# A two-layer graph network on one core: the sums of layers 0 and 1 moved into the edge loops, every one-hot of an entry on VectorE

## The chip, the core and the metric

The kernel runs on one core of a Trainium2 chip. The metric is the time of the device in microseconds, the median of several executions. TensorE is called PE in the profile (its weight loads PEld), VectorE DVE, ScalarE ACT, GpSimd POOL and SyncE SP.

## What is computed

12500 nodes with 16 features, 400000 edges, sorted by `dst`. Two graph layers follow each other; the first consists of two convolutions, so that the kernel has three passes over all edges, called layers 0, 1 and 2.

```python
# layers 0 and 1 (edge_index = [src, dst]; sums by src)
w = relu(edge_attr @ w1 + b1) @ w2 + b2            # 320 weights of an edge
x = node_attr[dst]                                 # layer 0
msg = concat(einsum('ei,eij->ej', x, wa), einsum('ei,eij,ec->ejc', x, wb, sh1))
out = segment_sum(msg, src) / max(count(src), 1)   # 28 columns and the count
...                                                # norms; s0, v0 from out
msg = einsum('ei,eij->ej', s0[dst], wa) + einsum('eic,ec,eij->ej', v0[dst], sh1, wb)
node1 = segment_sum(msg, src) / max(count(src), 1) # layer 1, 16 columns
x = layernorm(x + norm(node1))
# layer 2 (sums by dst)
msg = einsum('ei,eio->eo', x[src], W_rel[edge_type]) * e
x = layernorm(x + segment_sum(msg, dst))
```

## The kernel before

**Groups, turns, slots.** A group is 640 edges, 5 tiles of 128 (`G` = 5, `GE` = 640), and there are 625 groups (`NG`). Every engine has a queue of its own, written by `pipelined` (L76): it takes a list of steps with lags and goes through slots; in slot n it does, in the order of the list, each step for group n - lag. Five slots are one turn of the loop (`U` = 5, 125 turns), and buffers exist five times. Nothing else sets the order: an engine takes its queue as it stands and waits at each step for counts of semaphores (`need`).

**Layers 0 and 1** have two stages each.

`conv_pass` (L1010) makes messages. Edges are sorted by `dst`, so a group reads its node rows from a window of 128 nodes: SyncE loads edge features (in layer 1 the hidden values), targets and window (`load`, L1056); ScalarE makes a one-hot of the targets (`find_reads`: distance and reads), TensorE multiplies it with the window (`read_window`, L1127) and ScalarE takes the rows from PSUM (`take_rows`, L1197). TensorE makes the edge weights in two batches of 2 and 3 tiles (`weights_first`, `weights_second`, L1140); in layer 0 it also makes the hidden values (`hidden`, L1116), which ScalarE takes from PSUM (`relu`, L1190). VectorE multiplies weights by rows (`multiply_first`, `multiply_second`, L1271) and sums (`reduce`, L1288). The fp32 message is split into three bf16 parts: ScalarE makes the high part (`high`, L1204), VectorE subtracts (`without_high`, rest, L1302), ScalarE the middle (`middle`, L1209), VectorE subtracts (`without_middle`, low_rest, L1309), ScalarE the low part (`low`, L1214). GpSimd scatters the 5 tiles of payload to their places in `sorted`, a table in HBM in the order of 49 buckets of `src` (L1099). In layer 0 the place is found by counts in PSUM that run through all groups (`rank`, `pick_rank`, `place`). The directions of all edges lie in SBUF as `rhat`.

`bucket_pass` (L1352) then sums. An entry is 640 rows of `sorted` together with one bucket; there are 625 entries and 50 extra ones (`FIX`) for groups of rows in which a bucket begins. SyncE loads the rows (`got`), ScalarE makes code, VectorE four one-hots of 256 columns and ScalarE the fifth (`which`), TensorE sums by ten matmuls (L1408), VectorE adds the block to a column of the table that it reads from `entry_col` (L1429).

`node_stage` divides and normalizes. **Layer 2** (`edge_pass`) gathers rows of `src` on GpSimd (L709) and sums by `dst` in windows; its loop is not in the diff but for names.

The orders of layer 1 that the prediction needs are these lists of (lag, step):

```python
pe:  [(1, weights_first), (0, read_window), (1, weights_second)]
act: [(5, low), (4, high), (0, find_reads), (0, take_rows), (4, address), (4, middle)]
dve: [(0, along_products), (3, without_middle), (0, along_sums), (1, reduce),
      (0, multiply_first), (2, without_high), (0, multiply_second)]
```

## Time and profile before

| | |
|---|---|
| median of 3 executions | 14317.55 us (14317.32 to 14322.03) |
| the profiled execution | 14324.86 us, its span 14323.1 us |
| busy, share of the span | PE 69%, DVE 74%, ACT 48%, POOL 63% |
| edge loops of layers 0, 1, 2 | 3999, 3980, 3978 us |
| summing of layers 0, 1 | 977, 939 us |
| granted clock of TensorE, mean | 0.815 |

Busy time is the union of an engine's instructions, so that short instructions that overlap count less in it than their number times their mean. An average over the span mixes stages, and the loops have to be read one by one.

### The profile page before, as it was taken

What the parts mean: (1) busy time and instruction counts of PE and PEld (TensorE: products, weight loads), DVE (VectorE), ACT (ScalarE), POOL (GpSimd) and SP (SyncE); (2) the same over time, 40 slices, a digit from 0 to 9 for tenths busy, and PEclk for the clock granted to TensorE, in tenths of its full rate; (3) what the DMA queues carried; (4) which work ended last, traced back from release to release, by engine and by line L of the source; (5) the groups of instructions that cost most, each with busy time, mean ns of one, the idle gap of its engine ahead of it and who ended that gap; (6) DMA issues with size and microseconds to landing.
All of it is one profiled execution on the core that took longest, in us unless ns stands there. A gap on an engine that the chain in (4) does not pass through costs nothing. (4 is left out here: it accounts for less than half of the span.)

```text
span 14323.1 us, 300138 instructions
## 1 busy us (share of the span) xinstructions
PE 9932.2 (69%) x64617; PEld 5627.1 (39%) x64617; DVE 10557.3 (74%) x22678; ACT 6909.4 (48%) x19056; POOL 8993.1 (63%) x9389
## 2 busy tenths in 40 slices
PE   3877777777766657767677776634377777777776
PEld 1555555445444534444444444333233333333332
DVE  7888888888878876666666666677777777777776
ACT  1555555555547754444444444377533333333332
POOL 1777777777770007777777777700177777777775
PEclk9999999999985558887887888755588888888888
DMA  2333333333323323223222233212222222222221
GB/s 69 88 86 86 86 86 86 86 86 86 86 74 84 87 81 62 60 60 60 60 59 60 59 60 60 51 47 48 46 40 40 40 40 40 40 40 40 40 40 31
DMA packets 1249992, 889.34 MB, mean 62 GB/s; under 512 B 594579, under 2 KB 1157499, under 8 KB 1248651
## 3 DMA queue, kind: packets, MB, share of 16 engines
q1 hardware_dynamic: 949928, 744.04, 22.0%
q0 software_dynamic: 300000, 144.60, 5.8%
q8 instruction: 21, 0.34, 0.0%
q14 instruction: 43, 0.35, 0.0%
HBM read 682.18 MB, written 205.38 MB: 62 GB/s over the span
## 5 line engine op out<-in xcount | busy, mean ns | idle before, releaser
L709 POOL DMA_INDIRECT rows_2w<-x_tab,idx_2w x3125 | 2960.2, 947 | 1965.0 <-DMA types_2w<-short 1012.9
L1099 POOL DMA_INDIRECT sorted<-payload_0w,dest_0w x3125 | 3010.8, 963 | 985.4 <-issue 926.6
L1099 POOL DMA_INDIRECT sorted<-payload_1w,dest_1w x3125 | 2998.9, 960 | 977.0 <-issue 923.2
L1140 PE MATMUL ps_w_1w<-w_sb,hid_1w 128*128 128x320 f32 x6250 | 2558.2, 551 | 818.2 <-DVE prod_1w L1271 818.2
L1140 PE MATMUL ps_w_0w<-w_sb,hid_0w 128*128 128x320 f32 x6250 | 2086.3, 466 | 843.5 <-DVE prod_0w L1271 841.9
L758 PE MATMUL ps_w_2w<-rel_parts,onehot_2w 128*128 128x272 bf16 x9375 | 1923.7, 323 | 996.1 <-DVE prod_2w L953 932.5
L1140 PEld LDWEIGHTS ps_w_1w<-w_sb,hid_1w 128*128 128x128 f32 x6250 | 1354.7, 235 | 1667.6 <-DVE prod_1w L1271 1200.6
L1408 PE MATMUL ps_block_s<-got_s,which_s 128*128 128x85 bf16 (+1 forms) x13500 | 995.2, 244 | 1015.2 <-ACT which_s L1394 634.6
L819 ACT ACTIVATE in_window_2w<-distance_2w,ones 128x640 f32<-128x640 f32 x625 | 517.3, 828 | 2326.2 <-PE ps_sum_2w L774 2326.0
L1140 PEld LDWEIGHTS ps_w_0w<-w_sb,hid_0w 128*128 128x128 f32 x6250 | 1123.3, 196 | 1304.5 <-DVE prod_0w L1271 981.8
L953 DVE TENSOR_TENSOR prod_2w<-ps_w_2w,rows_2w 128x544 f32<-128x544 f32 x1250 | 1030.5, 861 | 613.3 <-DMA rows_2w<-x_tab,idx_2w 601.7
L758 PEld LDWEIGHTS ps_w_2w<-rel_parts,onehot_2w 128*128 128x128 bf16 x9375 | 725.3, 105 | 1897.4 <-DVE prod_2w L953 1074.1
L774 PE MATMUL ps_sum_2w<-in_window_2w,msg_2w 128*32 128x128 f32 x6250 | 1439.5, 318 | 5.0 <-DVE msg_2w L989 5.0
L1408 PEld LDWEIGHTS ps_block_s<-got_s,which_s 128*128 128x128 bf16 x13500 | 784.4, 128 | 1226.5 <-DVE table_s L1429 808.5
L1420 DVE TENSOR_SCALAR which_s<-span,code_s 128x256 bf16<-128x256 bf16 x5400 | 1176.4, 281 | 120.3 <-ACT code_s L1381 107.8
L1271 DVE TENSOR_TENSOR prod_0w<-ps_w_0w,rows_0w 128x640 f32<-128x640 f32 x1250 | 1233.5, 987 | 20.8 <-PE ps_w_0w L1140 20.3
L1271 DVE TENSOR_TENSOR prod_1w<-ps_w_1w,rows_1w 128x640 f32<-128x640 f32 x1250 | 1226.8, 982 | 3.0 <-PE ps_w_1w L1140 3.0
L1288 DVE TENSOR_REDUCE msg_0w<-prod_0w 128x100 f32<-128x1600 f32 x625 | 1132.0, 1811 | 0.0
L1288 DVE TENSOR_REDUCE msg_1w<-prod_1w 128x80 f32<-128x1600 f32 x625 | 1130.1, 1808 | 0.0
L814 ACT ACTIVATE distance_2w<-places,keyed 128x128 f32<-128x128 f32 x3125 | 981.2, 389 | 111.0 <-DVEq L872 30.0
L970 DVE TENSOR_REDUCE msg_2w<-prod_2w 128x85 f32<-128x1360 f32 x625 | 974.1, 1559 | 0.0
L1116 PE MATMUL ps_in_0w<-feat_0w,w_sb 128*96 128x320 f32 x2500 | 863.3, 472 | 3.7 <-DMA window_0w<-x_parts 3.7
(283 smaller groups left out, 12771.3 us busy)
## 6 DMA issues: line engine op xcount, KB each, us to landing
targets_0w<-short SPq DMA_DIRECT2D x625, 160.0 KB
targets_1w<-short SPq DMA_DIRECT2D x625, 160.0 KB
types_2w<-short SPq DMA_DIRECT2D x625, 160.0 KB
got_s<-sorted SPq DMA_DIRECT2D x675, 120.0 KB, 2.0
feat_0w<-eaT SPq DMA_DIRECT2D x625, 120.0 KB
hidden<-hid_0w SPq DMA_DIRECT2D x625, 120.0 KB
hid_1w<-hidden SPq DMA_DIRECT2D x625, 120.0 KB
sorted<-payload_0w,dest_0w POOLq DMA_INDIRECT x3125
```

Source lines behind the costliest of these rows:

```text
L709: nc.gpsimd.indirect_dma_start(out=rows[:, u, g, :], out_offset=None, in_=table, in_offset=bass.IndirectOffsetOnAxis(ap=idx[:, u, frm, g:g ...
L758: mm = nc.tensor.matmul(ps_w[:, g, 0:wcols], onehot[:, u, g * P:(g + 1) * P], rel_parts[:, k, :], start=k == 0, stop=k == 2)
L774: mm = nc.tensor.matmul(ps_sum[0:fw, u % 3, 0:P], msg[:, u, g, start:start + fw], in_window[:, u, g, :], start=g == 0, stop=g == G - 1)
L814: ins = nc.scalar.activation(distance[:, g * P:(g + 1) * P], places[:], ACT.Abs, bias=from_first[:, bass.ds(n * G + g, 1)], scale=-1.0)
L953: nc.vector.tensor_tensor(prod[:, PROD[u], g0:g1, :].rearrange("p g (j i) -> p g j i", i=ni), ps_w[:, g0:g1, 0:wcols].rearrange("p g (j i) ...
L970: nc.vector.reduce_sum(msg[:, u, :, 0:nj], prod[:, PROD[u]].rearrange("p g (j i) -> p g j i", i=ni), AX.X).then_inc(msg_ready if layer == ...
L1099: nc.gpsimd.indirect_dma_start(out=table, out_offset=bass.IndirectOffsetOnAxis(ap=dest[:, u, g:g + 1], axis=0), in_=payload[:, u, g, :], i ...
L1140: mm = nc.tensor.matmul(ps_w[:, g, 0:W], hid[:, u, g * P:(g + 1) * P], w2_sb[:, layer, :], start=True, stop=True)
L1271: nc.vector.tensor_tensor(prod[:, PROD[u], g0:g1, :].rearrange("p g (j i) -> p g j i", i=ni), ps_w[:, g0:g1, 0:W].rearrange("p g (j i) -> ...
L1288: nc.vector.reduce_sum(msg[:, u, :, 0:nj], prod[:, PROD[u]].rearrange("p g (j i) -> p g j i", i=ni), AX.X).then_inc(msg_ready if layer == ...
L1408: mm = nc.tensor.matmul(ps_block[:, u, h * ncols:(h + 1) * ncols], which[:, u, g, h * P:(h + 1) * P], got_parts[:, u, g, 0:ncols], start=g ...
L1420: ins = nc.vector.tensor_scalar(which[:, u, g, :], span[:], code[:, u, g:g + 1], None, ALU.is_equal)
```

## The change

Five parts. (1) The edges are cut in five chunks of 25 turns (125 groups); the ranks of layer 0 jump at each chunk, so that `sorted` is ordered by bucket within a chunk (`jump_parts`, added to PSUM by three matmuls at each turn). (2) `bucket_pass` is gone. Its steps stand in the lists of `conv_pass`, 28 turns (`OFFSET`) later than the loads of the edges. Each chunk has 125 + 50 entries, in all 875 a layer; seven are handled in a turn, in five batches of 2, 1, 2, 1, 1 (`TAKEN`). The loop on each engine goes on for 28 turns behind the last group. (3) All five one-hots of an entry are made on VectorE. (4) To make room in PSUM and SBUF: the hidden values of layer 0 go through one bank in two halves, the block sums get one bank in layer 0 and two in layer 1, rest, low_rest, reads and rank_prod get three buffers in place of five. (5) `rhat` moves to HBM (`ways`), and SyncE loads its part for every group.

```diff
+CHUNKS = 5
+CT = TURNS // CHUNKS
+CG = CT * U
 FIX = 50
-ENTRIES = NG + FIX
+PER = CG + FIX
+ENTRIES = CHUNKS * PER
+TAKEN = ((0, 1), (2,), (3, 4), (5,), (6,))
+V = 7
+OFFSET = CT + 3
...
-                    for c in range(0, NT, CHUNK):
-                        width = min(CHUNK, NT - c)
...
+                    for c in range(CHUNKS):
+                        for k in range(0, CG * G, TALLY):
+                            width, at = min(TALLY, CG * G - k), c * CG * G + k
...
+            banks = ((0, 0, 0, 0, 0), (0, 1, 0, 1, 0))[layer]
+            free_since = ((0, 0, 0, 0, 0), (0, 2, 1, 1, 1))[layer]
...
                         need(sp, rows_mm, n - U + 1)
                         sp.sem_inc(passed)
+                        need(sp, msg_ready if layer == 0 else turned, n - U + 1)
                         e0 = n * GE
+                        sp.dma_start(way[:, u].rearrange("p g k -> p (g k)"), ways[:, bass.ds(n * G * 3, G * 3)]).then_inc(in_ready[u], 16)
...
+                    def load_sorted(turn, u):
...
+                        need(sp, block_sums, batch - U + 1)
+                        sp.sem_inc(passed)
+                        for v in TAKEN[u]:
+                            row = sp.value_load(entry_row[0:1, bass.ds(turn * V + v, 1)], min_val=0, max_val=E - GE)
+                            sp.dma_start(got[:, v].rearrange("p g f -> p (g f)"),
+                                         table[bass.ds(row, GE), :].rearrange("(p g) f -> p (g f)", p=P)).then_inc(sorted_in[v], 16)
...
+                    def sum_block(turn, u):
+                        batch = turn * U + u
+                        need(pe, block_added, batch - free_since[u])
+                        for v in TAKEN[u]:
+                            need(pe, sorted_in[v], 16 * (turn + 1))
+                            need(pe, which_ready, turn * V + v + 1)
...
+                    if layer == 0:
+                        pipelined(pe, [(1, weights_first), (0, hidden_first), (0, read_window), (1, weights_second), (0, hidden_second),
+                                       (1, rank), (OFFSET * U + 4, sum_block)])
+                    else:
+                        pipelined(pe, [(1, weights_first), (0, read_window), (1, weights_second), (OFFSET * U + 4, sum_block)])
...
+                    after = OFFSET * U
                     if layer == 0:
-                        pipelined(act, [(6, low), (5, high), (0, find_reads), (1, relu), (1, take_rows), (5, address), (5, middle)])
+                        pipelined(act, [(6, low), (5, high), (0, find_reads), (1, relu_first), (1, take_rows), (after + 2, relative),
+                                        (5, address), (1, relu_second), (5, middle)])
                     else:
-                        pipelined(act, [(5, low), (4, high), (0, find_reads), (0, take_rows), (4, address), (4, middle)])
+                        pipelined(act, [(5, low), (4, high), (0, find_reads), (0, take_rows), (after + 2, relative), (4, address),
+                                        (4, middle)])
...
+                    def find_which(turn, u):
+                        need(dve, block_sums, turn * U + u - U + 1)
+                        for v in TAKEN[u]:
+                            need(dve, code_ready, turn * V + v + 1)
+                            for g in range(G):
+                                ins = nc.vector.tensor_scalar(which[:, v, g, :], span[:], code[:, v, g:g + 1], None, ALU.is_equal)
+                            ins.then_inc(which_ready, 1)
...
                     if layer == 0:
-                        pipelined(dve, [(3, vectors), (1, multiply_first), (4, without_middle), (1, multiply_second), (0, find_member),
-                                        (1, pick_rank), (3, without_high), (2, reduce), (1, place)])
+                        pipelined(dve, [(after + 5, add_block), (3, vectors), (1, multiply_first), (4, without_middle), (after + 3, find_which),
+                                        (1, multiply_second), (0, find_member), (1, pick_rank), (3, without_high), (2, reduce), (1, place)])
                     else:
-                        pipelined(dve, [(0, along_products), (3, without_middle), (0, along_sums), (1, reduce), (0, multiply_first),
-                                        (2, without_high), (0, multiply_second)])
+                        pipelined(dve, [(after + 5, add_block), (0, along_products), (3, without_middle), (0, along_sums), (1, reduce),
+                                        (0, multiply_first), (after + 3, find_which), (2, without_high), (0, multiply_second)])
```

TensorE, layer 1, the loop in steady state, one slot and the start of the next, before (ps_w are the edge weights, ps_in the rows of the window):

```order
L1140 MATMUL ps_w_1w<-w_sb,hid_1w 128x320 x2
L69 ISA x2
L1127 MATMUL ps_in_1w<-window_1w,reads_1w 128x32 x15
L1140 MATMUL ps_w_1w<-w_sb,hid_1w 128x320 x3
L69 ISA
L1140 MATMUL ps_w_1w<-w_sb,hid_1w 128x320 x2
```

and now (ps_block is the sum of an entry, which its one-hots):

```order
L1228 MATMUL ps_w_1w<-w_sb,hid_1w 128x320 x2
L76 ISA x2
L1215 MATMUL ps_in_1w<-window_1w,reads_1w 128x32 x15
L1228 MATMUL ps_w_1w<-w_sb,hid_1w 128x320 x3
L76 ISA x3
L1272 MATMUL ps_block_1w<-got_1w,which_1w 128x48 x10
L76 ISA
L1228 MATMUL ps_w_1w<-w_sb,hid_1w 128x320 x2
```

The ten matmuls of an entry stand between the three weight matmuls of one slot and the two of the next.

VectorE, layer 1, one slot of the loop, before:

```order
L1254 TENSOR_TENSOR turn_prod_1w<-rows_1w,rhat 128x60
L1309 TENSOR_TENSOR low_rest_1w<-rest_1w,payload_1w 128x80
L1260 TENSOR_REDUCE rows_1w<-turn_prod_1w 128x5x4
L69 REGISTER_ALU x2
L1288 TENSOR_REDUCE msg_1w<-prod_1w 128x80
L69 REGISTER_ALU
L1271 TENSOR_TENSOR prod_1w<-ps_w_1w,rows_1w 128x640
L1302 TENSOR_TENSOR rest_1w<-msg_1w,payload_1w 128x80
```

and now:

```order
L1476 TENSOR_TENSOR sums_1w<-ps_block_1w,sums_1w 128x2x48
L76 REGISTER_ALU x2
L1384 TENSOR_TENSOR turn_prod_1w<-rows_1w,way_1w 128x60
L1439 TENSOR_TENSOR low_rest_1w<-rest_1w,payload_1w 128x80
L1390 TENSOR_REDUCE rows_1w<-turn_prod_1w 128x5x4
L76 REGISTER_ALU x2
L1418 TENSOR_REDUCE msg_1w<-prod_1w 128x80
L76 REGISTER_ALU
L1401 TENSOR_TENSOR prod_1w<-ps_w_1w,rows_1w 128x640
L76 REGISTER_ALU x2
L1466 TENSOR_SCALAR which_1w<-span,code_1w 128x256 x5
L1432 TENSOR_TENSOR rest_1w<-msg_1w,payload_1w 128x80
```

The addition of an older entry stands ahead of the slot, and the one-hots of an entry stand between the first product and rest.

SyncE, layer 0, one slot of the loop, now:

```order
L1130 DMA way_0w<-ways 128x15
L1132 ISA
L1132 DMA feat_0w<-eaT 48x640
L1135 ISA
L1135 DMA targets_0w<-short 128x640
L1136 ISA
L1136 TENSOR_LOAD first
L1136 ISA x2
L1137 ISA
L1137 DMA window_0w<-x_parts 128x48
```

Before, feat was the first of these. The load of way now stands ahead of it, and the wait for the messages of five groups back ahead of both.

## Rows read from the trace of the kernel before

**Rows 1.** Stages by windows: stretch, its us, busy us (x instructions) by engine, clock.

```profile
core 0: us, PE busy (x) PEld busy (x) DVE busy (x) ACT busy (x) POOL busy (x), PEclk, DMA share, GB/s
...
299.00:4298.00 3999.00, 3097.79 (x19377) 1986.12 (x19377) 3225.78 (x5625) 2197.89 (x6250) 3010.79 (x3125) 0.94 0.32 85
4298.00:5275.00 977.00, 607.41 (x6750) 479.85 (x6750) 792.17 (x3378) 741.15 (x2025) 0.00 (x0) 0.50 0.32 85
...
5340.00:9320.00 3980.00, 2765.86 (x15625) 1612.81 (x15625) 2644.85 (x4375) 1725.53 (x5000) 2998.89 (x3125) 0.81 0.30 59
9320.00:10259.00 939.00, 387.77 (x6750) 304.51 (x6750) 745.48 (x3377) 741.20 (x2025) 0.00 (x0) 0.50 0.20 48
...
10312.00:14290.00 3978.00, 2984.48 (x15723) 1203.42 (x15723) 2827.05 (x5651) 1498.77 (x3751) 2960.17 (x3125) 0.85 0.24 40
```

**Rows 2.** Groups by line, whole span: busy us, mean ns of one | idle before.

```profile
L1099 POOL DMA_INDIRECT sorted<-payload_1w,dest_1w x3125 | 2998.9, 960 | 977.0 <-issue 923.2 <-ACT payload_1w L1214 44.1 <-ACT payload_1w L1226 6.4
...
L1420 DVE TENSOR_SCALAR which_s<-span,code_s 128x256 bf16<-128x256 bf16 x5400 | 1176.4, 281 | 120.3 <-ACT code_s L1381 107.8 <-issue 2.0 <-PE ps_block_s L1408 0.4
...
L1181 ACT ACTIVATE reads_1w<-distance_1w,ones 128x640 bf16<-128x640 f32 x625 | 517.6, 828 | 59.0
...
L1190 ACT ACTIVATE hid_0w<-ps_in_0w,b_sb 96x640 f32<-96x640 f32 x625 | 485.5, 777 | 96.9 <-PE ps_in_0w L1127 89.5 <-PE ps_in_0w L1116 5.2 <-issue 0.7
...
L1429 DVE TENSOR_TENSOR table_s<-ps_block_s,table_s 128x170 f32 (+1 forms) x1350 | 399.7, 296 | 248.8 <-issue 115.9 <-PE ps_block_s L1408 75.3 <-DVE table_s L1429 2.8
```

**Rows 3.** Timeline of layer 1: start us, us, engine, line; one group of edges.

```profile
7001.46 2.08 PE L1140 MATMUL ps_w_1w<-w_sb,hid_1w 128*128 128x320 f32 x4 [2.06 <-DVE prod_1w L1271]
...
7005.26 0.24 DVE L1309 TENSOR_TENSOR low_rest_1w<-rest_1w,payload_1w 128x80 f32<-128x80 f32 x1 [1.56 <-ACT payload_1w L1209]
...
7007.27 0.81 DVE L1271 TENSOR_TENSOR prod_1w<-ps_w_1w,rows_1w 128x640 f32<-128x640 f32 x1
...
7008.14 1.34 PE L1140 MATMUL ps_w_1w<-w_sb,hid_1w 128*128 128x320 f32 x4 [1.47 <-DVE prod_1w L1271]
7008.15 1.15 DVE L1271 TENSOR_TENSOR prod_1w<-ps_w_1w,rows_1w 128x960 f32<-128x960 f32 x1
...
7009.59 0.54 PE L1127 MATMUL ps_in_1w<-window_1w,reads_1w 128*128 128x32 bf16 x15
...
7010.25 0.30 ACT L1197 ACTIVATE rows_1w<-ps_in_1w 128x160 f32<-128x160 f32 x1 [0.71 <-PE ps_in_1w L1127]
...
7010.64 0.26 ACT L1209 ACTIVATE payload_1w<-rest_1w 128x80 bf16<-128x80 f32 x1
...
7010.93 0.24 DVE L1309 TENSOR_TENSOR low_rest_1w<-rest_1w,payload_1w 128x80 f32<-128x80 f32 x1 [1.50 <-ACT payload_1w L1209]
```

**Rows 4.** Timeline of the summing of layer 1.

```profile
9603.19 0.58 PE L1408 MATMUL ps_block_s<-got_s,which_s 128*128 128x48 bf16 x10 [0.86 <-ACT which_s L1394]
...
9604.16 0.87 DVE L1420 TENSOR_SCALAR which_s<-span,code_s 128x256 bf16<-128x256 bf16 x4 [0.19 <-ACT code_s L1381]
```

**Rows 5.** Timeline of the first loads of layer 0.

```profile
298.98 0.34 SPq L1067 DMA_DIRECT2D feat_0w<-eaT  x1
...
303.36 0.83 ACT L1177 ACTIVATE distance_0w<-targets_0w,minus_node 128x640 f32<-128x640 uint16 x1 [220.29 <-DMA window_0w<-x_parts]
```

**Rows 6.** Timeline of VectorE in layer 0.

```profile
2009.48 0.21 DVE L1294 TENSOR_TENSOR msg_0w<-msg_0w,rhat 128x60 f32<-128x60 f32 x1
...
2010.62 0.30 DVE L1309 TENSOR_TENSOR low_rest_0w<-rest_0w,payload_0w 128x140 f32<-128x140 f32 x1 [0.17 <-ACT payload_0w L1209]
```

**Rows 7.** One line of layer 2, the gathers of GpSimd: ns min/median/max.

```profile
L709 POOL DMA_INDIRECT rows_2w<-x_tab,idx_2w x3125: 940/945/1106, 10327.2 to 14238.5; - x196
```

**Rows 8.** One line of layer 2, a one-hot on VectorE.

```profile
L913 DVE TENSOR_SCALAR onehot_2w<-types_2w,lane x625: 377/386/615, 10326.4 to 14231.8; 128x640 bf16<-128x640 uint16 x157
```

**Rows 9.** Groups by line, the counting in the setup.

```profile
L451 PE MATMUL ps_count<-member,ones_bf 128*128 128x500 bf16 (+1 forms) x343 | 74.2, 360 | 32.8 <-DVE member L497 32.8
```

**Rows 10.** DMA issues by line: KB, us to landing.

```profile
sv_parts<-sv_split_n0w SPq DMA_DIRECT2D x1, 2352.0 KB, 10.3
```

More of the change, by code:

```diff
@@ L649, in edge_pass @@
                 presets = 2 if conv else 1
-                loads = 3 + (layer == 2) - into_window
+                loads = 4 - into_window
                 @block.sync
@@ L1126, in read_window @@
                             for k in range(3):
[L1127 to L1128 removed]
+                                mm = nc.tensor.matmul(ps_in[:, ROWS_AT + g * gw:ROWS_AT + (g + 1) * gw],
+                                                      reads[:, RING[u], g * P:(g + 1) * P], window[:, u, k, :], start=k == 0, stop=k == 2)
                         mm.then_inc(rows_mm, 1)
@@ L1156, in rank @@
                         need(pe, rank_read, n)
+                        if u == 0 and not (isinstance(n, int) and n == 0):
+                            row = pe.value_load(jump_row[0:1, bass.ds(turn, 1)], min_val=0, max_val=CHUNKS - 1)
+                            for k in range(3):
+                                nc.tensor.matmul(ps_rank[:, 0:G * HALF], eye_bf[:],
+                                                 jump_parts[:, bass.ds(row, 1), k, :].rearrange("p a b -> p (a b)"),
+                                                 start=False, stop=True, skip_group_check=True)
                         if not (isinstance(n, int) and n == 0):
@@ new lines, in add_block @@
+                    def add_block(turn, u):
+                        need(dve, block_sums, turn * U + u + 1)
+                        for v in TAKEN[u]:
+                            at = (v - TAKEN[u][0]) * 2 * ncols
+                            col = dve.value_load(entry_col[0:1, bass.ds(turn * V + v, 1)], min_val=0, max_val=HALF - 1)
+                            part = sums[:, :, bass.ds(col, 1), :].rearrange("p h b f -> p h (b f)")
+                            need(dve, entries_added, turn * V + v)
+                            ins = nc.vector.tensor_tensor(part, ps_block[:, banks[u], at:at + 2 * ncols].rearrange("p (h f) -> p h f", h=2),
+                                                          part, ALU.add).then_inc(entries_added, 1)
+                        need(dve, entries_added, turn * V + TAKEN[u][-1] + 1)
+                        dve.sem_inc(block_added)
@@ L1443, in node_semaphores @@
+                    nc.vector.drain()
+        def bucket_semaphores(layer, st):
+            return ([sem(f"sorted_in{v}_s{layer}", st) for v in range(V)],
+                    *(sem(f"{what}_s{layer}", st) for what in ("code_ready", "which_ready",
+                                                               "block_sums", "block_added", "entries_added")))
         def node_semaphores(layer, st):
```

432 lines of the change are left out of this document (213 added, 219 removed).

## The prediction

> **What bounds the kernel now.** I read first how the 14323.1 us of the profiled span divide into stages, then which engine never rests inside them, then one loop of each stage in order of time. The stages are 3999 us for the edge loop of layer 0, 977 for its summing, 3980 and 939 for layer 1, and 3978 for layer 2 [rows 1]; the rest, 450 us, is the setup and the node stages. In the edge loops no engine is busier than 81%, which says little, because POOL's gaps are not waits: one scatter costs 0.96 us of POOL and is followed by 0.30 us of "issue" (923 us over 3125) [rows 2]. Five scatters of 1.26 us are 6.3 us for a group of 640 edges, and 3980 / 625 = 6.37 is the pace of the loop. So **GpSimd's scatters bound both edge loops**. VectorE's sum there is 3226 / 625 = 5.16 us in a group of layer 0 and 2645 / 625 = 4.23 in layer 1 [rows 1].
>
> Under that bound lies a second one, which the averages hide. In layer 1 VectorE stops once in a group, ahead of low_rest, for "middle" of ScalarE (L1209): for 1.56 and 1.50 us in the two groups shown [rows 3]. The loop of time around it can be read from the same rows: low_rest at 7005.26, first product done at 8.08 (all on VectorE), then TensorE's two weight matmuls until 9.48, its window read until 10.13, ScalarE's rows at 10.25, middle at 10.64, and low_rest again at 7010.93. That is **5.67 us from one engine to the next and back**, only 0.6 us under the pace of POOL. Anything put on this ring costs time once the 0.6 are used up.
>
> **The change, part by part.**
>
> *The summing stages go.* That removes 977 + 939 us [rows 1]. What they did comes back in three places: in the edge loops, from turn 28 on; in a tail of 28 turns behind each loop; and in more entries, since each of five chunks has its own 50 extra ones (875 a layer for 675).
>
> *Work of one entry on VectorE.* Before, four one-hots and one addition took 792 / 675 = 1.17 us of VectorE in layer 0 and 745 / 675 = 1.10 in layer 1 [rows 1]. A one-hot adds 1176.4 / 5400 = 0.22 [rows 2], so five make it 1.39 and 1.32. A group gets 1.4 entries: 1.95 and 1.85 us. VectorE's sum becomes 7.1 us in layer 0 and 6.1 in layer 1. The column that each addition reads by register costs gaps as well (116 us "issue" ahead of 1350 additions [rows 2], there with 0.87 us of one-hots as cover); where two additions follow each other that cover is gone. I take 0.3 us a group, between 0 and 0.6: 7.4 and 6.4. By sums alone layer 0 would thus go from POOL's 6.4 to VectorE's 7.4, and layer 1 would stay at about 6.4.
>
> *Layer 1: the ring.* The order on TensorE decides this, not its sum. Its queue is now: two weight matmuls, window read, three weight matmuls, the block matmuls of an entry, then the next two weight matmuls. The block matmuls have lag 144 and the one-hots that they wait for lag 143, and VectorE makes those one-hots right behind the first product that the next weight matmuls wait for. So the next weights can no longer start at the end of the first product: they stand in the queue behind one-hots and block matmuls of the same slot. Onto the 5.67 us ring come
> - one-hots of an entry, 5 x 0.22 = 1.1 us (four take 0.87 [rows 4]);
> - the last entry's ten block matmuls, 0.58 us at the clock of 1.2 GHz [rows 4], which is all that the summing stage was granted (0.50 [rows 1]); I take 0.5;
> - ScalarE's code of an entry, which now stands between rows and middle, 0.2 (the two stand 0.39 us apart with two small activations between them [rows 3]).
>
> A slot with one entry is then 5.67 + 1.1 + 0.5 + 0.2 = 7.5 us, and one with two 5.67 + 2.2 + 0.5 + 0.4 = 8.8. One slot of five is worse: with two banks for five batches, batch 0 of a turn may only be summed once the addition of the batch just before it is done, and that addition stands behind the second product (1.15 us less overlap [rows 3]) and the correction; with 0.3 for itself [rows 2] and the matmuls of the first entry, which are no longer covered, that is 2.0 more, 10.8. The mean of the five slots (three with one entry) is (3 x 7.5 + 8.8 + 10.8) / 5 = 8.4 us. TensorE does 3.8 us of weights and window read in it at the upper clock, and its pause grows from 2 us to some 4. Layer 1 has a granted clock of 0.81 now [rows 1], and after a pause the four records of the two weights took 2.08 us instead of 1.34 [rows 3]. I expect two slots of three on the lower clock, two thirds of (0.74 + 0.1): 0.6. **9.0 us a group**. The bounds are 7.5 (only the one-entry ring counts everywhere) and 9.9 (the lower clock throughout, 0.84, and 0.6 for handovers).
>
> *Layer 0: VectorE, and a load that is released late.* The same order does less harm here, because the weights of a group are multiplied one slot later. But the directions of the edges are now loaded group by group, and the load for group n+5 waits until "vectors" of group n is done, which is third-last in the life of a group. SyncE's queue holds all loads of the group behind that wait. From the first of the three old loads to ScalarE's start on them were 303.36 - 298.98 = 4.4 us [rows 5]; with 0.5 for the new one in front and 0.3 for the wait, 5.2. Then follow on ScalarE and TensorE distance (0.83 [rows 5]) and reads (0.83 [rows 2]), 1.7; half of hid, whose whole takes 0.78 [rows 2], 0.4; rows (0.2); the second half of hidden, two records as wide as the four that took 1.34 [rows 3], 0.7; the other half of hid, 0.4; middle and handovers (0.5): 9.1 us from vectors to the without_middle of the same group, one slot later. From vectors to without_middle VectorE itself needs 0.95 (1.14 less the wait of 0.17 [rows 6]). Two slots must hold 9.1 + 7.4 - 0.95 = 15.55, so a group takes **7.8 us**; before turn 28, with 5.2 of VectorE's work, 6.5. The bounds are 7.1 (VectorE's sum) and 8.8 (a lower clock stretches weights and hidden).
>
> *The tail.* 196 entries a layer alone: 1.39 of VectorE and the gaps of the additions, about 1.8 us each, **353 us** a layer (1.44 each would be 282, 2.2 would be 431).
>
> *The setup.* The directions are written out, 4688 KB; 2352 KB took 10.3 us [rows 10], so 20. The counting issues 35 matmuls of at most 100 columns where it had 7 (343 of them, 74 us [rows 9]); each with a weight load of its own. Hidden behind VectorE's 1.6 us a bucket it costs nothing, in the open 90 us; I take 40. Lists of 245 in place of 49: 25. Together 85.
>
> *Cost nothing:* layer 2 (its loop is the same and is bound by POOL's gathers), the addresses and payload copies, the smaller rings of reads, rest and low_rest (each needs only what the ring above has already waited for), and the 0.3 us of code on ScalarE in layer 0. The scatters are no longer last to finish, so their cover of 1.3 to 2.7 us a group is idle time of POOL.
>
> **The sum.** Layer 0: 140 groups x 6.5 = 910, 485 x 7.8 = 3783, tail 353, in all 5046 for 4976: +70. Layer 1: 140 x 6.37 = 892, 485 x 9.0 = 4365, tail 353, in all 5610 for 4919: +691. Setup +85. That is 14323 + 846 = 15169 for the profiled span. The profiled execution took 14324.9 in all, 7.3 us over the median, and its span is 5.5 us over it, so I say **15165 us**, slower by 5.9%.
>
> **A rule against the change.** In layer 2 a one-hot of the same kind runs on VectorE beside POOL's gathers: the gathers keep 940 to 1106 ns with a median of 945 [rows 7], the one-hots a median of 386 ns and at most 615 [rows 8]. The Trainium skill, SBUF — State Buffer, section "A bandwidth-pool intuition that's wrong (but worth ruling out)", says that a VectorE instruction in a two-port mode keeps GpSimd from writing descriptors until it ends. The trace does not bear that out for one long one-hot in a group; seven short ones are not in it, and the rule makes a rival below.
>
> **The rivals.**
> - **The engines' sums decide (faster).** If TensorE's queue is served early enough, layer 1 runs at POOL's 6.4 and layer 0 at VectorE's 7.4: 910 + 3589 + 353 = 4852 (-124) and 892 + 3104 + 353 = 4349 (-570), with the setup 14323 - 609 = 13714. For it: VectorE's sum fits under POOL's, and TensorE has room. Against it: 0.6 us of slack on a ring that gets 1.8 or more. It decides from the point at which the additions to the ring stay under 0.7 us.
> - **The ring is short (slightly slower or none).** Layer 1 at 7.5 throughout: 892 + 3638 + 353 = 4883 (-36), layer 0 as above: 14323 - 36 + 70 + 85 = 14442.
> - **One-hots hold up the scatters.** No ring, but each of the seven one-hots of a group of 1.4 entries delays POOL by its 0.22: 6.3 + 1.5 = 7.8 in both layers. 5046 (+70) and 892 + 3783 + 353 = 5028 (+109): 14587. This is the rule of the Trainium skill's page SBUF — State Buffer at work.
> - **The lower clock in both layers.** Layer 1 at 9.9, layer 0 at 8.8: 892 + 4802 + 400 = 6094 (+1175), 910 + 4268 + 400 = 5578 (+602): 16185. For it: the pauses of TensorE grow in layer 1. Against it: layer 0 had 0.94 and keeps its share of work.
> - **The change doesn't overlap:** entries wait for their chunk's scatters and the summing comes behind the loops, with 1750 entries for 1350. 14323 + 400 x 1.4 + 85 = 14970. The offset of 28 turns for chunks of 25 leaves three turns, 96 us, so this is unlikely.
>
> **Chances.** Forecast, the rings at or near the sizes above, 0.58; the lower clock in both 0.12; no overlap 0.04; one-hots against scatters 0.05; short ring 0.09; sums decide 0.12. The forecast's own spread is 14700 to 15700. The range must leave out no more than 0.2: below it lie the sums and the shortest form of the ring, above it the clock case's far half. 14420 to 16000. Slower by over 0.2% 0.86, within it 0.02, faster 0.12; 0.2% is about what a measurement of this kernel can tell from no change.
>
> **What would show it.** In the changed profile: layer 1's loop from turn 28 at 9 us a group, and 6.4 before; TensorE's first weight matmul there waiting for one-hots, or starting right behind block matmuls; VectorE's longest wait still low_rest for middle, and growing to 2 us a group; POOL waiting for payloads; granted clock of layer 1 under 0.8. In layer 0 from turn 28: 7.8 us, ScalarE's distance waiting for loads, VectorE idle 0.4 us a group. The tails: 350 us each at clock 0.5. If layer 1 runs under 7 us a group the ring is not there and I am wrong in sign; if layer 0 runs over 9, TensorE's clock or its single bank (each sum waits for the addition before it) is what I undervalued.

## The result, and the profile after

The changed kernel takes 17051.98 us (median of 4, 17033.37 to 17054.9) against 14317.43 us (median of 4): a ratio of 1.191, 95% interval 1.189 to 1.193. It is slower, as forecast, but by 19% and not by 6%: the time lies 1052 us above the upper end of the range. The profiled span is 17031.5 us.

The same view as [rows 1], stretches by windows, of the changed kernel. For each layer they are the loop before the first entry (the first one-hot), the loop with entries (to the last load of edges), and the tail.

```profile
core 0: us, PE busy (x) PEld busy (x) DVE busy (x) ACT busy (x) POOL busy (x), PEclk, DMA share, GB/s
331.00:1296.40 965.40, 743.15 (x4540) 447.46 (x4541) 735.18 (x1277) 537.91 (x1566) 668.38 (x694) 0.95 0.32 83
1296.40:6925.30 5628.90, 3534.25 (x21874) 2297.57 (x21872) 3386.31 (x8351) 1921.36 (x5941) 2304.11 (x2401) 0.79 0.24 62
6925.30:7396.00 470.70, 178.61 (x2087) 150.27 (x2087) 291.61 (x1250) 69.71 (x243) 29.73 (x31) 0.52 0.20 54
7466.00:8362.80 896.80, 616.88 (x3615) 363.62 (x3615) 612.72 (x1002) 395.18 (x1145) 657.42 (x686) 0.84 0.33 63
8362.80:12585.90 4223.10, 2564.16 (x18685) 1658.11 (x18685) 2827.83 (x7385) 1465.60 (x4504) 2327.56 (x2412) 0.77 0.27 54
12585.90:12967.00 381.10, 118.40 (x2075) 96.73 (x2075) 270.89 (x1241) 65.91 (x227) 27.09 (x28) 0.51 0.16 36
```

The first one-hot falls in slot 143, so the second and fifth stretch hold 481 groups. Layer 0 ran at 5628.9 / 481 = **11.70 us a group** there (forecast 7.8), layer 1 at 4223.1 / 481 = **8.78** (forecast 9.0). No engine is busy for more than 63% of the layer 0 stretch. TensorE's mean granted clock in layer 0 is 0.95 ahead of the entries and 0.79 with them.

Against the forecast's sum, with the start at the first load (339.9): layer 0 took 956 + 5629 + 471 = 7056 for 5046 (+2010), layer 1 897 + 4223 + 381 = 5501 for 5610 (-109), and the first load came 41 us later than before for 85 (-44). That makes +1857, and the span is 1862 over the forecast's 15169. So **one term is as large as the whole miss: the 7.8 us of layer 0**, 481 x 3.9 = 1877. The other misses nearly cancel: tails and start of layer 0 are longer than forecast, layer 1 and the setup shorter.

The groups by line of the whole span, as [rows 2]:

```profile
L1183 POOL DMA_INDIRECT sorted<-payload_0w,dest_0w x3125 | 3002.2, 961 | 3640.1 <-ACT payload_0w L1332 2814.2
L1183 POOL DMA_INDIRECT sorted<-payload_1w,dest_1w x3125 | 3012.1, 964 | 2147.4 <-ACT payload_1w L1332 1342.8
...
L1288 ACT ACTIVATE distance_0w<-targets_0w,minus_node 128x640 bf16<-128x640 uint16 x625 | 517.2, 828 | 3680.5 <-DMA window_0w<-x_parts 3680.5
...
L1439 DVE TENSOR_TENSOR low_rest_0w<-rest_0w,payload_0w 128x140 f32<-128x140 f32 x625 | 190.5, 305 | 2346.0 <-ACT payload_0w L1327 2346.0
L1272 PE MATMUL ps_block_1w<-got_1w,which_1w 128*128 128x48 bf16 x8750 | 425.3, 203 | 1915.4 <-DVE which_1w L1466 1278.9
```

A scatter costs what it did (961 and 964 ns, before 960), but GpSimd now waits 2814 us in layer 0 and 1343 in layer 1 for payloads; before it was 50 in layer 1 (44.1 and 6.4, [rows 2]). The largest wait of layer 0 is ScalarE's for the window: 3680 us in 620 waits, 5.9 each.

**Layer 0: who holds the loads?** Waits of SyncE's queue, stretch 2500 to 5500 us (us in total, times, longest):

```profile
SPq L1158 <- PE ps_block_0w L1272: 1585.0, 255, 7.9
```

One line, and no other: SyncE stands at L1158, the wait in `load_sorted` for the sums of five batches back. The wait that the prediction put there, the way load's for the messages (L1130 behind L1424), is absent. TensorE, in the same stretch, waits for ScalarE's rows:

```profile
PE ps_in_0w L1199 <- ACT rows_0w L1315: 1085.9, 256, 6.3
```

One slot of the timeline (start us, us, engine, line):

```profile
4002.72 0.34 SPq L1137 DMA_DIRECT2D window_0w<-x_parts  x1
4002.92 0.22 DVE L1424 TENSOR_TENSOR msg_0w<-msg_0w,way_0w 128x60 f32<-128x60 f32 x1 [0.24 <-DVE sums_0w L1476]
...
4005.44 0.83 ACT L1288 ACTIVATE distance_0w<-targets_0w,minus_node 128x640 bf16<-128x640 uint16 x1 [7.87 <-DMA window_0w<-x_parts]
...
4007.45 0.22 ACT L1315 ACTIVATE rows_0w<-ps_in_0w 128x80 f32<-128x80 f32 x1
...
4007.76 1.35 PE L1199 MATMUL ps_in_0w<-feat_0w,w_sb 128*96 128x320 f32 x2 [5.47 <-ACT rows_0w L1315]
...
4009.32 0.92 PE L1272 MATMUL ps_block_0w<-got_0w,which_0w 128*128 128x85 bf16 x10
...
4009.92 0.30 DVE L1439 TENSOR_TENSOR low_rest_0w<-rest_0w,payload_0w 128x140 f32<-128x140 f32 x1 [5.95 <-ACT payload_0w L1327]
...
4010.04 2.48 PE L1228 MATMUL ps_w_0w<-w_sb,hid_0w 128*128 128x320 f32 x4
...
4011.14 0.34 SPq L1161 DMA_DIRECT2D got_0w<-sorted  x1
...
4011.87 0.33 SPq L1130 DMA_DIRECT2D way_0w<-ways  x1
...
4014.07 0.33 SPq L1137 DMA_DIRECT2D window_0w<-x_parts  x1
...
4016.38 0.83 ACT L1288 ACTIVATE distance_0w<-targets_0w,minus_node 128x640 bf16<-128x640 uint16 x1 [5.59 <-DMA window_0w<-x_parts]
```

It reads as a closed chain with no overlap. Distance to rows on ScalarE and TensorE 2.3 us; hidden, rank and block matmuls to 4010.24, 2.5; SyncE issues got 0.9 later and then way, 1.6 in all; the loads of the next group, from way to the next distance, 4.5. That is 10.94 us for a slot with one entry. By the lists: TensorE's block matmuls stand last in its slot n, behind the second half of `hidden`, which waits for ScalarE's rows of group n; ScalarE takes these behind the reads of group n+1, so it needs the loads of n+1; and these stand in SyncE's queue behind `load_sorted` of slot n (lag 140), which waits for the sums of five batches back, the block matmuls of TensorE's slot n-1 (lag 144). So each slot's sums need the loads that waited for the sums of the slot before. One link comes from part four of the change: the second half of `hidden` waits for the rows because it goes through the bank that the first half and the rows are in. Before, TensorE waited for rows nowhere between 2000 and 4290 us of layer 0. No run gave that bank back, so it isn't tested whether the chain would close without this link. The vectors that the way load of 4011.87 needs was done at 4003.14, 8.7 us earlier.

**Layer 1: the ring of the prediction.** One slot of the timeline:

```profile
10505.13 0.24 DVE L1439 TENSOR_TENSOR low_rest_1w<-rest_1w,payload_1w 128x80 f32<-128x80 f32 x1 [1.86 <-ACT payload_1w L1327]
...
10507.14 0.81 DVE L1401 TENSOR_TENSOR prod_1w<-ps_w_1w,rows_1w 128x640 f32<-128x640 f32 x1
...
10507.83 0.96 POOL L1183 DMA_INDIRECT sorted<-payload_1w,dest_1w  x1 [0.30 <-issue]
10507.87 1.06 DVE L1466 TENSOR_SCALAR which_1w<-span,code_1w 128x256 bf16<-128x256 bf16 x5
...
10509.08 0.56 PE L1272 MATMUL ps_block_1w<-got_1w,which_1w 128*128 128x48 bf16 x10 [2.73 <-DVE which_1w L1466]
...
10509.46 2.48 PE L1228 MATMUL ps_w_1w<-w_sb,hid_1w 128*128 128x320 f32 x4
...
10511.73 0.58 PE L1215 MATMUL ps_in_1w<-window_1w,reads_1w 128*128 128x32 bf16 x15
...
10513.53 0.24 DVE L1439 TENSOR_TENSOR low_rest_1w<-rest_1w,payload_1w 128x80 f32<-128x80 f32 x1 [2.76 <-ACT payload_1w L1327]
```

Against the same pieces in [rows 3]: one-hots (1.06) and block matmuls (0.4 until the weights start) stand between the first product and the weights, the four weight records take 2.48 us, for 1.34 in the slot of [rows 3] that ran at the upper clock, and low_rest to low_rest is 8.40 us.

SyncE stands at L1158 in layer 1 too, between 9000 and 12500 us:

```profile
SPq L1158 <- PE ps_block_1w L1272: 1516.4, 394, 6.2
```

The first experiment below changes layer 1's list in the same way. ScalarE's wait for the window there falls from 1356 to 50 us in the whole layer, and yet a group gets only 0.08 us shorter, so in layer 1 this wait cost next to nothing.

### The profile page after: what moved, and what is told of

It is laid out like the page before. It is cut to its first block and busy times, and to the rows that moved or that the text cites. A ratio compares the mean times of both kernels' runs of the same rounds, so it can differ in the third digit from the quotient of the medians.

```text
span 17031.5 us, 326257 instructions
## 1 busy us (share of the span) xinstructions
PE 10837.2 (64%) x70369; PEld 6306.0 (37%) x70370; DVE 11297.3 (66%) x26445; ACT 5959.2 (35%) x17381; POOL 8995.7 (53%) x9389
## 5 line engine op out<-in xcount | busy, mean ns | idle before, releaser
L1228 PE MATMUL ps_w_1w<-w_sb,hid_1w 128*128 128x320 f32 x6250 | 2780.1, 591 | 206.9 <-DVE prod_1w L1401 206.9
L1199 PE MATMUL ps_in_0w<-feat_0w,w_sb 128*96 128x320 f32 x2500 | 1196.2, 569 | 2193.7 <-ACT rows_0w L1315 2189.8
L1228 PE MATMUL ps_w_0w<-w_sb,hid_0w 128*128 128x320 f32 x6250 | 2436.8, 529 | 97.8 <-ACT hid_0w L1302 54.6
L1288 ACT ACTIVATE distance_0w<-targets_0w,minus_node 128x640 bf16<-128x640 uint16 x625 | 517.2, 828 | 3680.5 <-DMA window_0w<-x_parts 3680.5
L1228 PEld LDWEIGHTS ps_w_1w<-w_sb,hid_1w 128*128 128x128 f32 x6250 | 1473.4, 256 | 800.4 <-issue 365.1
L1439 DVE TENSOR_TENSOR low_rest_0w<-rest_0w,payload_0w 128x140 f32<-128x140 f32 x625 | 190.5, 305 | 2346.0 <-ACT payload_0w L1327 2346.0
L1272 PE MATMUL ps_block_1w<-got_1w,which_1w 128*128 128x48 bf16 x8750 | 425.3, 203 | 1915.4 <-DVE which_1w L1466 1278.9
L1228 PEld LDWEIGHTS ps_w_0w<-w_sb,hid_0w 128*128 128x128 f32 x6250 | 1313.4, 229 | 543.7 <-issue 251.8
L1199 PEld LDWEIGHTS ps_in_0w<-feat_0w,w_sb 128*96 128x96 f32 x2500 | 471.4, 212 | 2685.3 <-issue 2624.3
L1272 PEld LDWEIGHTS ps_block_1w<-got_1w,which_1w 128*128 128x128 bf16 x8750 | 353.9, 109 | 2180.3 <-issue 2180.2
```

Of the source, the lines that this page charges most:

```text
L1199: nc.tensor.matmul(ps_in[0:DH, 0:GE // 2], w1_sb[:], feat[:, u, c * (GE // 2):(c + 1) * (GE // 2)], start=True, stop=True).then_inc(hid_mm, 1)
L1228: mm = nc.tensor.matmul(ps_w[:, g, 0:W], hid[:, u, g * P:(g + 1) * P], w2_sb[:, layer, :], start=True, stop=True)
L1272: mm = nc.tensor.matmul(ps_block[:, banks[u], at:at + ncols], which[:, v, g, h * P:(h + 1) * P], got_parts[:, v, g, 0:ncols], start=g == 0 ...
L1288: nc.scalar.activation(distance[:], targets[:, u, :], ACT.Abs, bias=minus_node[:, bass.ds(n, 1)]).then_inc(measured, 1)
```

## Experiments

I call the closed chain through SyncE's wait for the sums theory A. Theory B is the prediction's way load. Theory C is TensorE's single bank for the hidden values and its clock. Rates below are (last distance - first one-hot) / 481, as above.

**The rows of an entry asked for two slots later.**

```diff
-pipelined(sp, [(0, load)] + ([(2, store_hidden)] if layer == 0 else []) + [(OFFSET * U, load_sorted)],
+pipelined(sp, [(0, load)] + ([(2, store_hidden)] if layer == 0 else []) + [(OFFSET * U + 2, load_sorted)],
```

> SyncE asks for the rows of an entry two slots later (lag 142 in place of 140), so that its wait for the sums of five batches back is met two slots earlier, and the next group's edge loads no longer stand behind the block matmuls of the slot before. Theory A (in layer 0 the edge loads of group n+1 stand in SyncE's queue behind the wait for the sum of slot n-1 to n, a ring through SyncE, ScalarE and TensorE): layer 0 falls from 11.7 us a group to between 7.8 and 8.8, layer 1 stays at 8.8, total 15300 to 15800 us. Theory B (the wait of the way load for the messages of five groups back holds the edge loads): layer 0 stays at 11.7, total 17050. Theory C (TensorE's single bank for the hidden values and the lower clock): 11.7, 17050.

Measured: 15111.27 us (2 runs), ratio to the kernel before 1.056 (1.053 to 1.058). Layer 0 fell to **7.80 us a group**, layer 1 to 8.70. One number in one list gave back 1941 us. The total is 189 us under the interval that theory A gave, though the 7.80 is inside its range for layer 0. The loop with entries, and SyncE's waits between 2500 and 5500 us, are now these:

```profile
1288.90:5039.70 3750.80, 2885.90 (x21874) 1853.60 (x21872) 3370.73 (x8347) 1935.38 (x5941) 2306.40 (x2398) 0.96 0.35 93
```

```profile
SPq L1130 <- DVE msg_0w L1424: 740.4, 324, 4.9
SPq L1158 <- PE ps_block_0w L1272: 193.0, 139, 7.1
```

Only now does the prediction's late load appear, and its pieces can be checked: vectors starts, way goes out 0.42 later, the window 2.21 after that, distance 2.41 after that, 5.04 us in all for 5.2 in the prediction. From vectors to the without_middle of the same group (low_rest at 3010.01) it is 9.25 us for 9.1.

```profile
3000.10 0.75 PE L1199 MATMUL ps_in_0w<-feat_0w,w_sb 128*96 128x320 f32 x2 [1.18 <-ACT rows_0w L1315]
...
3000.76 0.22 DVE L1424 TENSOR_TENSOR msg_0w<-msg_0w,way_0w 128x60 f32<-128x60 f32 x1 [0.15 <-DVE sums_0w L1476]
...
3000.90 0.54 PE L1272 MATMUL ps_block_0w<-got_0w,which_0w 128*128 128x85 bf16 x10
...
3001.18 0.33 SPq L1130 DMA_DIRECT2D way_0w<-ways  x1
...
3001.85 1.34 PE L1228 MATMUL ps_w_0w<-w_sb,hid_0w 128*128 128x320 f32 x4 [0.40 <-DVE prod_0w L1401]
...
3003.39 0.33 SPq L1137 DMA_DIRECT2D window_0w<-x_parts  x1
...
3005.80 0.83 ACT L1288 ACTIVATE distance_0w<-targets_0w,minus_node 128x640 bf16<-128x640 uint16 x1 [3.23 <-DMA window_0w<-x_parts]
...
3010.01 0.30 DVE L1439 TENSOR_TENSOR low_rest_0w<-rest_0w,payload_0w 128x140 f32<-128x140 f32 x1 [1.62 <-ACT payload_0w L1327]
```

These rows also bound what the clock had in the closed chain. TensorE's part of it, from the second half of hidden to the end of the block matmuls, took 2.48 us in the slot shown of the changed kernel and takes 1.34 here (3000.10 to 3001.44). So about 1.1 of the 10.94 us, by my estimate from these two slots, was the lower clock; 3.9 us a group went.

**The way load apart, the wait for the sums left.**

```diff
-                        need(sp, msg_ready if layer == 0 else turned, n - U + 1)
...
-                        sp.dma_start(way[:, u].rearrange("p g k -> p (g k)"), ways[:, bass.ds(n * G * 3, G * 3)]).then_inc(in_ready[u], 16)
+                        if layer == 1:
+                            need(sp, turned, n - U + 1)
+                            sp.dma_start(way[:, u].rearrange("p g k -> p (g k)"), ways[:, bass.ds(n * G * 3, G * 3)]).then_inc(in_ready[u], 16)
...
+                    def load_way(turn, u):
+                        n = turn * U + u
+                        need(sp, msg_ready, n - U + 1)
+                        sp.sem_inc(passed)
+                        sp.dma_start(way[:, u].rearrange("p g k -> p (g k)"), ways[:, bass.ds(n * G * 3, G * 3)]).then_inc(way_ready[u], 16)
...
-pipelined(sp, [(0, load)] + ([(2, store_hidden)] if layer == 0 else []) + [(OFFSET * U, load_sorted)],
+pipelined(sp, [(0, load)] + ([(2, load_way), (2, store_hidden)] if layer == 0 else []) + [(OFFSET * U, load_sorted)],
```

> In layer 0 the directions of a group are loaded by a step of their own two slots later, with a semaphore of their own that only VectorE's vectors waits for; the other edge loads no longer wait for the messages of five groups back. Theory A (SyncE stands at the wait for the sums): layer 0 stays at 11.3 to 11.8 us a group, total 16850 to 17080. Theory B (it stands at the wait for messages, the step in the prediction): layer 0 falls to 8.5 or less, total under 15500. Theory C: no change, 17050.

Measured: 16724.99 us (2 runs), ratio 1.168 (1.166 to 1.171), layer 0 at 11.19. Theory B falls as the cause: with its wait gone, only 0.5 us a group of 11.7 goes. The total is 125 us below theory A's interval. The way load's own issue also leaves the chain, 0.52 us of SyncE between way (4011.87) and feat (4012.39), which I had not counted; the size fits, but I have not shown it apart.

**Both rings opened.** As the first experiment, and in layer 1:

```diff
-pipelined(pe, [(1, weights_first), (0, read_window), (1, weights_second), (OFFSET * U + 4, sum_block)])
+pipelined(pe, [(1, weights_first), (0, read_window), (1, weights_second), (OFFSET * U + 5, sum_block)])
-pipelined(dve, [(after + 5, add_block), (0, along_products), (3, without_middle), (0, along_sums), (1, reduce),
+pipelined(dve, [(after + 6, add_block), (0, along_products), (3, without_middle), (0, along_sums), (1, reduce),
```

> The later rows of the first experiment, and in layer 1 the block matmuls and their additions one slot later (lags 145 and 146), so that TensorE finds the one-hots of the slot before done. Theory A with the prediction's ring of layer 1: layer 0 at 7.8 to 8.8, layer 1 from 8.8 to between 6.4 and 7.3, total 14200 to 14900. Rival: layer 1 is slow because TensorE has a lower clock or VectorE too much work, then it stays over 8.3 and the total over 15150.

Measured: 14319.07 us (8 runs), ratio 1.000 (0.999 to 1.001). Layer 1 fell from 8.70 to **7.07 us a group**, its clock rose from 0.78 to 0.87. With both rings opened, all of the 19% is gone: the kernel is level with the kernel before. Layer 1 is now uneven. TensorE waits in one slot of five:

```profile
8404.26 0.25 DVE L1476 TENSOR_TENSOR sums_1w<-ps_block_1w,sums_1w 128x96 f32 x1
...
8404.90 0.69 PE L1272 MATMUL ps_block_1w<-got_1w,which_1w 128*128 128x48 bf16 x20 [4.20 <-DVEq L1479]
```

**Part three alone.** The kernel before, its fifth one-hot on VectorE too:

```diff
-                on_dve, on_act = range(0, G - 1), G - 1
+                on_dve = range(G)
-                    pipelined(act, [(0, relative), (1, find_which), (0, measure)], turns)
+                    pipelined(act, [(0, relative)], turns)
```

> The kernel before with the fifth one-hot of an entry on VectorE too, nothing else changed. If a one-hot costs VectorE 0.22 us and VectorE bounds the summing: 0.22 x 1350 entries less what VectorE idled there for ScalarE's code (0.27 us an entry), so between 0 and +300 us; I take +40. If the one-hots on VectorE were the cause of the slowdown, far more than 300 would have to show here.

Measured: 14319.82 us (10 runs), ratio 1.000 (0.999 to 1.001). From the clearing of its table to the first instruction behind its last addition, VectorE's summing of layer 0 took 967.2 us before (4303.1 to 5270.3) and 966.8 now (4301.5 to 5268.3). In the stretch of [rows 1] VectorE is busy for 900 us in place of 792 and ScalarE for 204 in place of 741:

```profile
4298.00:5275.00 977.00, 605.18 (x6750) 475.32 (x6750) 900.12 (x4055) 204.04 (x675) 0.00 (x0) 0.50 0.32 85
```

So where the summing is a stage of its own, the one-hot's place costs nothing: the 0.16 us an entry that VectorE gained were idle. Inside the edge loops it has a price, which steps 3 and 4 below measure at 123 and 61 us, far too little for the slowdown.

**Can it beat the kernel before?** Four steps, each on top of the last. Step 1 is the first experiment, the way load apart, and layer 1's later block matmuls. Step 2 moves layer 1's addition on VectorE:

```diff
-pipelined(dve, [(after + 6, add_block), (0, along_products), (3, without_middle), (0, along_sums), (1, reduce),
-                (0, multiply_first), (after + 3, find_which), (2, without_high), (0, multiply_second)])
+pipelined(dve, [(0, along_products), (3, without_middle), (0, along_sums), (1, reduce), (0, multiply_first),
+                (after + 5, add_block), (after + 3, find_which), (2, without_high), (0, multiply_second)])
```

Steps 3 (layer 0) and 4 (layer 1 too) make the fifth one-hot on ScalarE, in two activations a slot apart, last in ScalarE's list:

```diff
-                                        (5, address), (1, relu_second), (5, middle)])
+                                        (5, address), (1, relu_second), (5, middle), (after + 2, measure), (after + 3, fifth)])
...
-                            for g in range(G):
+                            for g in range(on_dve):
```

> The later rows, the directions of layer 0 in a load of their own, and in layer 1 the block matmuls a slot later. In the first experiment layer 0 ran at 7.80 us a group with SyncE standing before the way load for 740 us of 3000. If that wait (the late load of the prediction) is what bounds layer 0 once the wait for the sums is gone, layer 0 falls from 7.80 to VectorE's sum, 7.1 to 7.5 us, total 14030 to 14230 us. If it is TensorE's single bank for the block sums (332 us of 3000 there) or ScalarE's wait for the rows of an entry (465 of 3000), layer 0 stays at 7.7 to 7.8 and the total at 14280 to 14330.

> As the one before, and in layer 1 the addition of a block stands between the first product and the one-hots (lag 145) in place of ahead of the slot (lag 146). In the fourth experiment one slot of five took 10.4 us and the other four near 6 (7.07 in the mean): batch 0 of a turn shares its bank with batch 4 of the turn before, and TensorE waited 4.3 us for the addition. If that is all, the slot falls to the others' 6 to 6.6, layer 1 to 6.4 a group (GpSimd's scatters), 300 us less than the run before, total 13700 to 13950 us. Rival: VectorE's sum of 6.4 and its register reads bound layer 1 already; then it stays over 6.9.

> As the one before, with the fifth one-hot of layer 0 made by ScalarE in two activations at the end of its slot, part three of the change undone there. If VectorE's sum bounds layer 0 by now, 1.4 x 0.22 = 0.31 us a group go, 150 us over 485 groups, and the total falls by 100 to 170 us against the run before. If another ring bounds layer 0, no change, or some 50 us more for ScalarE's two activations between rows and middle of the next slot.

> As the last of the series, with the fifth one-hot on ScalarE in layer 1 too. Layer 1 runs at 6.79 us a group there. If VectorE's sum (6.1 and the reads of the additions) bounds it, 0.3 us a group go and the total falls by 100 to 150 us, to 13620 to 13680. If the window ring does (VectorE, TensorE, ScalarE's rows and middle), ScalarE's two activations of 0.5 us an entry come into it and the total rises by up to 200 us.

| step | us (runs) | ratio (interval) | layer 0, us a group | layer 1 |
|---|---|---|---|---|
| 1 | 14037.15 (2) | 0.980 (0.978 to 0.982) | 7.28 | 7.13 |
| 2 | 13895.21 (4) | 0.971 (0.969 to 0.972) | 7.28 | 6.80 |
| 3 | 13772.55 (4) | 0.962 (0.960 to 0.964) | 7.05 | 6.79 |
| 4 | 13711.72 (4) | **0.957 (0.956 to 0.959)** | 7.04 | 6.70 |

Step 1 shows that the late load held layer 0 once the wait for the sums was gone: 7.80 fell to 7.28, near VectorE's sum (3370.73 / 481 = 7.0 busy in the first experiment's loop, before the gaps of the additions). Step 2 missed its size, though not its total: 142 us and not 300. TensorE's wait for additions fell from 3.4 us a time (189.0 over 56) to 2.2 (127.3 over 59) in the stretch 7000 to 9000 us, so the shared bank still costs. Step 3 gave 123 us as expected where VectorE binds, step 4 only 61 of 100 to 150, so VectorE's sum is not the only thing that binds layer 1; what else does I didn't test. The last one beats both kernels, 4.3% under the one before.

**The sums earlier on TensorE.** If the closed chain is what costs, it can also be cut on TensorE. In the changed kernel, layer 0:

```diff
-pipelined(pe, [(1, weights_first), (0, hidden_first), (0, read_window), (1, weights_second), (0, hidden_second),
-               (1, rank), (OFFSET * U + 4, sum_block)])
+pipelined(pe, [(1, weights_first), (OFFSET * U + 4, sum_block), (0, hidden_first), (0, read_window),
+               (1, weights_second), (0, hidden_second), (1, rank)])
```

> The changed kernel with one step moved: in layer 0 the block matmuls stand on TensorE right behind the first weights of the slot, ahead of hidden and the window read, in place of last. SyncE's list and the loads are as in the changed kernel. Theory A (SyncE's wait for the sums ties the edge loads of the next group to the end of TensorE's slot): the sum that SyncE waits for no longer stands behind work that needs this slot's loads, the ring opens, layer 0 falls from 11.7 us a group to between 7.6 and 8.8, total 15100 to 15650 us. If the first experiment helped for another reason (the loads of entries going out at a better moment), layer 0 stays over 10.5 and the total over 16450.

Measured: 17959.17 us (2 runs), ratio 1.254 (1.251 to 1.256), layer 0 at **13.58 us a group**. Neither theory said that. The loop with entries, and waits of the stretch 2500 to 4500 us:

```profile
1290.40:7822.90 6532.50, 3852.71 (x21850) 2450.49 (x21849) 3381.45 (x8340) 1946.84 (x5942) 2306.08 (x2396) 0.75 0.20 53
```

```profile
ACT distance_0w L1288 <- DMA window_0w<-x_parts: 30.8, 58, 0.9
```
```profile
PE ps_block_0w L1272 <- DVEq L1479: 762.0, 147, 5.7
```
```profile
SPq L1158 <- PE ps_block_0w L1272: 1049.7, 147, 8.0
```

ScalarE's wait for the window is nearly gone, as theory A has it, although SyncE stands at L1158 longer than before, 7.1 us a group: that wait no longer stands between a slot's loads and the sums that need them. But another closed chain stands there: with a single bank the block matmuls wait for the addition of the batch before, the addition stands first in VectorE's next slot, behind all that waits for low_rest, and low_rest needs the window read that now stands behind the block matmuls. So I moved the addition too:

```diff
-pipelined(dve, [(after + 5, add_block), (3, vectors), (1, multiply_first), (4, without_middle), (after + 3, find_which),
+pipelined(dve, [(3, vectors), (1, multiply_first), (after + 4, add_block), (4, without_middle), (after + 3, find_which),
```

> As r8_sums_earlier_on_pe, and on VectorE in layer 0 the addition of a block stands behind the first product with lag 144, in place of first in the slot with lag 145. In r8 the wait of ScalarE for the window fell from 1693 us (of 3000) to 31 (of 2000), so SyncE's ring was open, but TensorE waited 5.2 us a group for the addition of the batch before (its single bank), and that stood behind low_rest of the same slot: 13.6 us a group. Theory A with that second ring named: with both gone layer 0 falls to 7.6 to 8.8 us a group, total 15000 to 15650. If the sums' place on TensorE is bad for a third reason, layer 0 stays over 10.5 and the total over 16450.

Measured: 15239.2 us (2 runs), ratio 1.063 (1.059 to 1.068), layer 0 at **7.62 us a group**, clock 0.99 in that stretch:

```profile
1290.20:4956.50 3666.30, 2787.29 (x21881) 1701.04 (x21880) 3355.92 (x8348) 1924.51 (x5941) 2308.02 (x2398) 0.99 0.36 95
```

The chain through SyncE is thus cut at a second place, without its wait being touched, with the same end for the loop as in the first experiment. The tail of layer 0 got longer, 642 us for 471.

The same two moves in the best version:

> The best kernel so far (13712 us, layer 0 at 7.04 us a group) with the same two moves in layer 0. TensorE waited 0.8 us a group for additions there; VectorE is busy for nearly the whole group. If VectorE's sum bounds, no change within 40 us; if TensorE's waits still cost, 50 to 200 us less.

Measured: 13945.58 us (4 runs), ratio 0.973 (0.970 to 0.976): 234 us worse than the best, outside both expectations. Layer 0's loop went from 7.04 to 7.24 us a group (98 us), and its tail from 456 to 602 us. TensorE's wait for additions is gone and a wait for one-hots stands in its place (244.6 us of 2000). In the tail nothing is left but one-hots, matmuls and additions. That the two new places make a closed chain there is my reading; I didn't test it.

## Why the prediction was right in sign and wrong in size

- **Layer 1's ring: right, and with it the sign.** 8.78 us for 9.0; low_rest's wait grew from 1.5 to 2.6 in the mean (1042.5 us, 397 times, between 9000 and 12500 us); the weights start behind the block matmuls, the clock is 0.77 with entries. Pushing the block matmuls one slot back took 1.63 us a group off, so the ring was the cause and not VectorE's sum. Layer 1 alone was 582 us slower than before (5501 for 4919), so the forecast of a slower kernel didn't hang on layer 0.
- **Layer 0: the step that failed** is "SyncE's queue holds all loads of the group behind that wait", with the wait being that for "vectors". The queue does hold them, but behind another wait that I had not costed (1585 us in 3000, 6.2 a time): `load_sorted` stands in the same queue and waits for the block matmuls of the slot. I had taken TensorE's ring apart for layer 1 and asked in layer 0 only about the load that the change added ahead of the edge loads, not about the one added behind them. The ring is 10.9 us for one entry, against the 7.8 that I summed; it made 1877 us. The single bank and the clock, which the prediction named for a layer 0 over 9 us, were not it: TensorE had no wait for additions between 2500 and 5500 us, and the clock was about 1.1 us of the chain.
- **The 7.8 itself was the next limit:** with the wait for the sums out of the way layer 0 ran at 7.80, and VectorE waited for middle 0.47 us a group (182.7 us of 3000; the prediction has 0.4). With the way load out too it ran at 7.28 (VectorE's sum, 7.4 in the prediction). Ahead of the entries the prediction wrote 6.5, but its own terms give (9.1 + 5.2 - 0.95) / 2 = 6.7, and 6.69 was measured (956.5 / 143).
- **The rival "lower clock in both layers"** was right that the clock of layer 0 falls (0.94 to 0.79) and lies nearer to the result than the forecast, but by luck: it has the clock as the cause, with 8.8 us a group. With one list number changed the clock of that stretch is 0.96 and 3.9 us a group are gone, of which the clock explains about 1.1. In layer 1 the lower clock was in the forecast already.
- **"One-hots hold up the scatters": no.** GpSimd's scatters keep 961 and 964 ns with seven one-hots a group on VectorE, and the one at 10507.83 took 0.96 us with five one-hots beside it (10507.87 to 10508.93). The rule of the Trainium skill, SBUF — State Buffer, "A bandwidth-pool intuition that's wrong (but worth ruling out)", is not seen at work in these runs.
- **"The change doesn't overlap": no.** The entries run in the loops from slot 143 on.
- **Tails:** 381 us in layer 1 and 471 in layer 0 for 353. 196 entries at 2.4 us in layer 0: its single bank was left out there (TensorE waited 285 us for additions in that tail, 77 in layer 1's). **Setup:** 41 us for 85.
- **The sums alone (13714, faster)** was the rival on the other side. The last version of the kernel comes to nearly that time, 13711.72, but by coincidence: it makes one one-hot of each entry on ScalarE, runs layer 0 at 7.04 for 7.4 and layer 1 at 6.70 for 6.4. With the order as written, the kernel was 3338 us over it.

## What to carry to other kernels

In queues that are served in order, a wait costs whatever stands behind it, on the DMA queue too. For every wait that a change adds, write down what stands behind it on its queue and follow that round through all engines until it comes back or ends; do it for each layer, and for the steps added behind the old ones as for those ahead. A lag larger by one or two slots took 3.9 us a group off here in layer 0 and 1.6 in layer 1, but a moved step can close another ring, as it did where one PSUM bank is shared (13.58 us a group). And a long wait on a queue is no proof: ask who needs what stands behind it.

## What the runs showed of the hardware that I had not expected

The amount of TensorE's work in a group didn't set its granted clock. The same matmuls of layer 0 were granted 0.75 at 13.58 us a group, 0.79 at 11.70, 0.96 at 7.80, 0.99 at 7.62 and 0.97 at 7.04. TensorE's longest kind of wait was 4.2 us in the mean at 11.70 (1085.9 us, 256 times) and 5.2 at 13.58 (762.0, 147 times), and 1.5 at 7.80 (356.3, 237 times). Four weight records of layer 0 took 2.48 us at the lower level (at 4010.04, in a slot with a wait of 5.47) and 1.34 at the upper (at 3001.85 of the first experiment, in a slot with one of 1.18). So a ring of waits lengthens itself: here the matmuls in it ran slower because it was there.
